# A fused attention and expert kernel: gathers spread over all eight batches, row sums on eight rows, half of a subtraction moved to GpSimd

**Trace summary.** How to read it: one execution, slowest core, us unless ns; L and a number is a source line. 1 busy time by engine, 2 the same in 40 slices (tenths; PEclk the granted TensorE clock), 3 DMA queues, 4 the chain that set the end, 5 groups by cost and what they waited for, 6 DMA issues and landing times. The chain is left out here.

```text
span 861.8 us, 16877 instructions
## 1 busy us (share of the span) xinstructions
PE 715.9 (83%) x5095; PEld 627.2 (73%) x5095; DVE 684.2 (79%) x1295; ACT 457.3 (53%) x1183; POOL 487.8 (57%) x418
## 2 busy tenths in 40 slices
PE   1711369999999997688898897988999999999993
PEld 1700158999999996567776776876888887888873
DVE  5189968757667665499999999999889888898895
ACT  1502133444444442566676665665677676776761
POOL 1100075555555550588889788787566565665651
PEclk9855589999999999899999999999999999999998
DMA  6200077999999994022222232222121111111112
GB/s 220 79 0 0 0 225 241 282 300 282 295 290 292 302 286 150 25 74 67 58 87 64 66 92 56 73 72 69 50 57 38 45 55 43 43 49 43 52 40 61
DMA packets 59854, 99.65 MB, mean 116 GB/s; under 512 B 9472, under 2 KB 35072, under 8 KB 59680
## 3 DMA queue, kind: packets, MB, share of 16 engines
q1 hardware_dynamic: 39344, 56.51, 21.0%
q0 software_dynamic: 9216, 25.18, 10.7%
q10 hardware_dynamic: 11248, 17.41, 5.4%
HBM read 77.96 MB, written 21.10 MB: 115 GB/s over the span
## 5 line engine op out<-in xcount | busy, mean ns | idle before, releaser
L761 POOL DMA_INDIRECT x_in<-xn_rows,token_of x128 | 123.9, 968 | 169.4 <-POOLq L240 80.7
L1397 POOL TENSOR_TENSOR pair_lo<-pair_f,pair_hi 128x512 fp32r<-128x512 f32 x64 | 91.0, 1421 | 81.7 <-ACT pair_hi L1241 81.2
L1211 ACT ACTIVATE w_f<-ps_s 128x1024 f32<-128x1024 f32 x64 | 65.8, 1028 | 80.7 <-PE ps_s L1071 80.7
L1381 POOL DMA_INDIRECT sh_raw<-slot_y,slots x64 | 88.8, 1388 | 33.0 <-POOLq L602 21.7
L820 DVE TENSOR_TENSOR he<-ps_gu,gate_e 64x256 f32<-64x256 f32 x128 | 54.7, 427 | 65.9 <-ACT gate_e L739 64.9
L1344 DVE TENSOR_TENSOR ot_lo<-ot_f,ot_hi 128x512 fp32r<-128x512 f32 x64 | 97.2, 1518 | 1.4 <-ACT ot_hi L1235 1.4
L1392 POOL TENSOR_TENSOR pair_f<-w_f 128x512 f32<-128x512 f32 x64 | 83.0, 1298 | 13.8 <-ACT w_f L1211 12.3
L1410 POOL TENSOR_TENSOR q_scale<-q_var,minus_half 128x4 f32<-128x4 f32 x64 | 73.1, 1143 | 28.4 <-DVE q_var L1356 27.2
L1337 DVE TENSOR_TENSOR w_lo<-w_f,w_hi 128x1024 fp32r<-128x1024 f32 x64 | 84.2, 1316 | 1.7 <-ACT w_hi L1219 1.5
L1069 PE MATMUL ps_q<-wa_hi,xs_hi 128*128 128x256 f32 x256 | 78.4, 306 | 0.0
L1174 PE MATMUL ps_acc<-wa_hi,ot_hi 128*128 128x256 f32 x256 | 71.4, 279 | 3.1 <-DVE ot_lo L1344 3.1
(11 more groups left out here) (221 smaller groups left out, 2264.7 us busy)
## 6 DMA issues: line engine op xcount, KB each, us to landing
we<-w_expert SPq DMA_DIRECT2D x128, 192.0 KB
slot_y<-y_out ACTq DMA_DIRECT2D x64, 256.0 KB, 4.7
rec_b<-rec_line SPq DMA_DIRECT2D x64, 256.0 KB, 3.3
wa_raw<-w_attn SPq DMA_DIRECT2D x16, 272.0 KB, 4.8
x_sb<-x SPq DMA_DIRECT2D x8, 256.0 KB, 5.6
xn_rows<-x_sb SPq DMA_DIRECT2D x2, 1024.0 KB, 4.8
x_in<-xn_rows,token_of POOLq DMA_INDIRECT x128
x_back<-x SPq DMA_DIRECT2D x8, 256.0 KB, 3.7
```

The costliest lines, as they stand in the source:

```text
L761: nc.gpsimd.indirect_dma_start(x_in[:, i, k, :], None, xn_rows, bass.IndirectOffsetOnAxis(token_of[:, 2 * d + k:2 * d + k + 1], 0)).then_i ...
L1381: nc.gpsimd.indirect_dma_start(picks[:, i, k, :], None, slot_y, bass.IndirectOffsetOnAxis(slots[:, at, k:k + 1], 0)).then_inc(picked_in[i] ...
L1397: nc.gpsimd.tensor_tensor(pair_lo[:, :], pair_f[:, :], pair_hi[:, :].bitcast(F32), ALU.subtract).then_inc(pair_lo_ready, 1)
```

**Timings so far.**

| What | Before |
|---|---|
| median of 3 runs | 861.73 us |
| profiled execution's own time | 863.67 us |
| its span | 861.8 us |
| granted TensorE clock, mean | 0.944 of full speed |
| PE busy | 715.9 us (83%) |
| DVE busy | 684.2 us (79%) |
| ACT busy | 457.3 us (53%) |
| POOL busy | 487.8 us (57%) |

**Computes.**

```python
xn = layernorm(x)                                  # x: 8 batches x 256 tokens x 256
s = attention(xn)                                  # 16 heads of 128, one shared k and v head
g = silu(experts(xn))                              # 64 experts, top 4 per token, and shared ones
return x + s * g

# attention
q = l2norm(...) * 4; k = l2norm(...) * 4
attn = softmax(q @ k.T);  out = layernorm((attn @ v) @ Wout) * g_out
# experts
out[n] = sum over 4 picked experts of score * expert(x[n])  +  shared(x[n])
```

**Patch.** The gathers go from two per unit in four batches to one per unit in all eight, and the weighted sums likewise; the Tanh and the last multiply follow. The row sums are laid on 8 rows of 64 instead of 4 rows of 128, so that 16 matmuls of 64 columns replace 8 of 128 and the reciprocal works on 8x64. The low part of the exponentials (w_lo) is made for key tile 0 by VectorE and for key tile 1 by GpSimd, in front of pair_lo. The core of the diff:

```diff
+        ROWS, ROW = 8, PAIR // 8
...
-        sum_rows = ps_sum[0:QT, 0:P]
+        sum_rows = ps_sum[0:ROWS, 0:ROW]
...
-                        for c in range(QT):
+                        for c in range(ROWS):
                             for w in (pair_hi, pair_lo):
-                                last = nc.tensor.matmul(sum_rows, pick_row[:, c, :], w[:, c * P:(c + 1) * P],
+                                last = nc.tensor.matmul(sum_rows, pick_row[:, c, :], w[:, c * ROW:(c + 1) * ROW],
...
                         pe.wait_ge(w_lo_ready, u - 2)
+                        pe.wait_ge(w_rest_ready, u - 2)
...
+                    if live(b, hp, 2):
+                        at, i, k = tile_of(b, hp, 2), ((hp - 2) // TOPK) % 2, (hp - 2) % TOPK
+                        dve.wait_ge(picked_in[i][k], 16 * (b + 1 if hp >= 2 else b))
...
+                        nc.vector.scalar_tensor_tensor(total[:, i, :], picks[:, i, k, :], gate_now[:, i, k:k + 1], total[:, i, :] if k else tile_rows(at),
+                                                       ALU.mult, ALU.add).then_inc(sum_step, 1)
...
-                        nc.vector.tensor_tensor(w_lo[:, i, :, :], w_f[:, :, :], w_hi[:, i, :, :].bitcast(F32), ALU.subtract).then_inc(w_lo_ready, 1)
+                        nc.vector.tensor_tensor(w_lo[:, i, 0, :], w_f[:, 0, :], w_hi[:, i, 0, :].bitcast(F32), ALU.subtract).then_inc(w_lo_ready, 1)
...
                         nc.gpsimd.tensor_tensor(pair_f[:, :], w_f[:, 0, :], w_f[:, 1, :], ALU.add).then_inc(pair_ready, 1)
-                    if mixed(b, hp, 0):
-                        fetch(b, hp, 0)
+                    if live(b, hp, 2):
+                        pool.wait_ge(w_hi_ready, u - 1)
+                        i = hp % 2
+                        nc.gpsimd.tensor_tensor(w_lo[:, i, 1, :], w_f[:, 1, :], w_hi[:, i, 1, :].bitcast(F32), ALU.subtract).then_inc(w_rest_ready, 1)
                     if live(b, hp, 2):
                         pool.wait_ge(pair_hi_ready, u - 1)
                         nc.gpsimd.tensor_tensor(pair_lo[:, :], pair_f[:, :], pair_hi[:, :].bitcast(F32), ALU.subtract).then_inc(pair_lo_ready, 1)
...
                         nc.gpsimd.tensor_tensor(q_scale[:, :], q_var[:, :], minus_half[:, 0:4], ALU.pow).then_inc(qscale_ready, 1)
-                    if mixed(b, hp, 0):
-                        fetch(b, hp, 1)
+                    if started(b):
+                        fetch(b, hp)
```

More of the change, by code:

```diff
@@ L838, in build @@
         QT = 2 * TT
-        pick_f = sbuf(attention, "pick_f", [P, QT, QT])
-        pick_row = sbuf(attention, "pick_row", [P, QT, QT], F32R)
+        ROWS, ROW = 8, PAIR // 8
+        pick_f = sbuf(attention, "pick_f", [P, ROWS, ROWS])
+        pick_row = sbuf(attention, "pick_row", [P, ROWS, ROWS], F32R)
         pick_set = sem("pick_set")
@@ L868, in build @@
         w_lo_ready = sem("w_lo_ready")
+        w_rest_ready = sem("w_rest_ready")
         pair_ready = sem("pair_ready")
@@ L887, in build @@
         gates_now = sem("gates_now")
-        picked_in = [[sem(f"picked_in{i}{h}") for h in range(2)] for i in range(2)]
+        picked_in = [[sem(f"picked_in{i}{k}") for k in range(TOPK)] for i in range(2)]
         sum_step = sem("sum_step")
@@ L923, in build @@
         pair_lo = sbuf(work, "pair_lo", [P, PAIR], F32R)
-        rec_rows = sbuf(work, "rec_rows", [QT, 2, P])
+        rec_rows = sbuf(work, "rec_rows", [ROWS, 2, ROW])
         rec_b = sbuf(work, "rec_b", [P, 2, PAIR])
@@ L942, in build @@
         ps_acc = psum(work_ps, "ps_acc", [P, TT, D])
-        sum_rows = ps_sum[0:QT, 0:P]
+        sum_rows = ps_sum[0:ROWS, 0:ROW]
         ps_kv = ps_sum[:, :].rearrange("p (t n) -> p t n", t=TT)
-        assert HP // 2 == TOPK and B == 2 * TOPK
-        MIXED = B // 2
+        assert HP == TT * TOPK
         UNITS_A = B * HP
@@ L956, in steps @@
                 for hp in range(HP):
-                    step(b, hp, True)
-            with eng.Fori(2, MIXED) as b:
+                    step(b, hp)
+            with eng.Fori(2, B) as b:
                 for hp in range(HP):
[L960 to L965, removed]
+                    step(b, hp)
             for hp in range(LATE):
-                step(B, hp, False)
+                step(B, hp)
         def live(b, hp, lag):
@@ L973, in live @@
             return 0 <= HP * b + hp - lag < UNITS_A
-        def mixed(b, hp, lag):
-            return not isinstance(b, int) or 0 <= HP * b + hp - lag < MIXED * HP
         def started(b):
@@ L995, in batch_tiles, with tile_of, tile_rows @@
             return some(b * TT, TT)
-        def tile_at(b, hp, back):
-            return some(TOPK * b + hp // 2 - back, 1)
+        def tile_of(b, hp, lag):
+            return TT * b + (hp - lag) // TOPK
+        def tile_rows(at):
+            return shared_y[:, some(at, 1), :].rearrange("p t d -> p (t d)")
         def out_moments(dve, b):
@@ L1045, in _, with step @@
             def _(sp):
-                def step(b, hp, mix):
+                def step(b, hp):
                     u = HP * b + hp
@@ L1058, in step @@
                         sp.wait_ge(rec_ready, u - 2)
-                        sp.dma_start(rec_line[i].rearrange("(c n) -> c n", c=QT), rec_rows[:, i, :]).then_inc(rec_stored[i], 16)
+                        sp.dma_start(rec_line[i].rearrange("(c n) -> c n", c=ROWS), rec_rows[:, i, :]).then_inc(rec_stored[i], 16)
                         sp.wait_ge(rec_stored[i], 16 * (HP // 2 * b + (hp - 1) // 2))
@@ L1107, in step @@
                         pe.wait_ge(pair_lo_ready, u - 2)
-                        for c in range(QT):
+                        for c in range(ROWS):
                             for w in (pair_hi, pair_lo):
-                                last = nc.tensor.matmul(sum_rows, pick_row[:, c, :], w[:, c * P:(c + 1) * P],
-                                                        start=(c == 0 and w is pair_hi), stop=(c == QT - 1 and w is pair_lo))
+                                last = nc.tensor.matmul(sum_rows, pick_row[:, c, :], w[:, c * ROW:(c + 1) * ROW],
+                                                        start=(c == 0 and w is pair_hi), stop=(c == ROWS - 1 and w is pair_lo))
                         last.then_inc(sums_done, 1)
                         pe.wait_ge(w_lo_ready, u - 2)
+                        pe.wait_ge(w_rest_ready, u - 2)
                         pe.wait_ge(w_hi_ready, u - 2)
@@ L1198, in step @@
                         keep_acc(act, b)
[L1199 to L1203, removed]
+                    if hp in (2, 6) and live(b, hp, 6):
+                        at, i = tile_of(b, hp, 6), ((hp - 6) // TOPK) % 2
+                        act.wait_ge(sum_step, TOPK * (at + 1))
+                        if live(b, hp, 14):
+                            act.wait_ge(gate_kept, at - 1)
                         nc.scalar.activation(tanh[:, i, :], total[:, i, :], ACT.Tanh, scale=0.5).then_inc(tanh_done, 1)
@@ L1209, in step @@
                             act.wait_ge(w_hi_ready, u - 2)
+                            act.wait_ge(w_rest_ready, u - 2)
                             act.wait_ge(pair_ready, u - 2)
@@ L1273, in combine @@
                 def combine(dve, b, hp):
[L1275 to L1292, removed]
@@ L1294, in step @@
-                def step(b, hp, mix):
+                    if hp % TOPK == 0 and live(b, hp, 0):
+                        at = tile_of(b, hp, 0)
+                        nc.vector.tensor_copy(gate_now[:, (hp // TOPK) % 2, :].unsqueeze(1), gates[:, some(at, 1), :]).then_inc(gates_now, 1)
+                    if hp in (3, 7) and live(b, hp, 7):
+                        at, i = tile_of(b, hp, 7), ((hp - 7) // TOPK) % 2
+                        dve.wait_ge(tanh_done, at + 1)
+                        nc.vector.scalar_tensor_tensor(tile_rows(at), tanh[:, i, :], 1.0, total[:, i, :], ALU.add, ALU.mult).then_inc(gate_kept, 1)
@@ new lines, in combine @@
+                    if live(b, hp, 2):
+                        at, i, k = tile_of(b, hp, 2), ((hp - 2) // TOPK) % 2, (hp - 2) % TOPK
+                        dve.wait_ge(picked_in[i][k], 16 * (b + 1 if hp >= 2 else b))
+                        dve.wait_ge(gates_now, at + 1)
+                        if k:
+                            dve.wait_ge(sum_step, TOPK * at + k)
+                        nc.vector.scalar_tensor_tensor(total[:, i, :], picks[:, i, k, :], gate_now[:, i, k:k + 1], total[:, i, :] if k else tile_rows(at),
+                                                       ALU.mult, ALU.add).then_inc(sum_step, 1)
@@ L1302, in step @@
                         last.then_inc(xs_ready, 1)
-                    if mix:
-                        combine(dve, b, hp)
+                    combine(dve, b, hp)
                     if hp in (1, 3) and (not isinstance(b, int) or b >= 2):
@@ L1309, in step @@
                         dve.wait_ge(out_normed, b)
-                        if mix:
-                            dve.wait_ge(gate_kept, TT * (b - 2) + i + 1)
```

(17 more changed lines are left out.)

**Effect.** Run time went up by 3.4%.

The changed kernel takes 890.37 us (median of four runs, 889.58 to 892.85); before it was 861.95 us in the same comparison. The ratio is 1.0338, 95% interval 1.0304 to 1.0372: about 28 us slower.

What follows compares the result with a forecast made beforehand. VectorE bounded attention's mixed half and TensorE the later; with TensorE and GpSimd then near 7 us, 7.5 us a unit was expected. A 16 us gain less an 11 us loss, about 5 us, gave 856 us, range 832 to 880.

Steps and rivals of the forecast that it cites:

- VectorE was to lose about 0.65 us a unit by half of w_lo: Mixed half of attention: VectorE sheds about 0.65 of w_lo's 1.39 us, part of about 1.5 us a unit.
- The prediction's rival at 882 us: GpSimd's chain and its slowing of VectorE's subtractions hold all units at 7.9 us; slower by over 0.5% had chance 0.29.
- GpSimd was to replace VectorE as a limit: Attention units: GpSimd's work sums to about 6.7 us plus some 0.3 once-a-batch work; 7.5 us expected in every unit.
- The gather was to push pair_lo: Later half of attention: gather ahead of the next pair_f delays pair_lo and TensorE's sums by part of its 1.4 us.
- The mixed half was to gain 16 us: First 32 attention units, limited by VectorE: from 8.0 to 7.5 us each, 32 x 0.5 = 16 us gained.
- The eight added matmuls: Row sums on TensorE: same columns in all, taken as 0.2 us a unit more.
- The filled hole: Later half of attention: GpSimd's wait of 2.1 us a unit for pair_hi, where the new 1.4 us subtraction fits.

**Why the prediction was wrong.**

The main cause: giving half of w_lo to GpSimd made VectorE's remaining half longer than the whole had been, and put the loss on the path to the scores. Both inputs of VectorE's subtraction lie in SBUF. It took 0.71 us when it got in ahead of GpSimd's half and up to 4.6 us when it came out behind a run of GpSimd instructions; the mean over a stretch was 2.50 to 2.54 us for 512 columns, where 1024 had taken 1.22 to 1.39. Behind it in VectorE's order stands qt_lo, the low part of q that the score matmuls read, and TensorE waited 42 us in all for qt_lo between 380 and 860 us, where it had waited 1.1. With one input of that instruction moved to PSUM, and GpSimd's work unchanged, it took 0.67 us and the kernel 846.7 us instead of 890.4. With the low parts made whole on VectorE, and the rest of the change kept, the kernel took 829.1 us.

The Trainium skill, page "SBUF — State Buffer", section "Who interferes with whom", says that a VectorE instruction with two SBUF inputs contends with a GpSimd instruction that reads SBUF. The same page of the Trainium skill, section "Summary: rules for kernel authors", says that in this case whichever issues second is blocked until the first is done. The trace agrees as to who contends: 0.67 us with one input in PSUM, 2.5 us with both in SBUF. The wait can go further than one instruction: at 704.03 us the subtraction began while pair_f ran, and it ended only 0.55 us behind the third GpSimd instruction in a row.

Point by point:

- VectorE was to lose about 0.65 us a unit by half of w_lo. This is the step that failed. The term was half of the duration that w_lo had before, by its elements; measured, VectorE's w_lo grew by 1.2 to 1.3 us a unit, ahead of qt_lo. The prediction's rival at 882 us had two parts: GpSimd's chain, and its slowing of VectorE's subtractions. The slowing is what happened, and at 890 us it cost somewhat more than the rival's price; the chain is not what held the units (next point). The trace of before had warned: ot_lo, the low part of the scaled product with v and as long as half of w_lo, took 1.52 us on average there, 1.4 to 2.9 where it came out behind pair_lo and 0.67 to 0.69 where it did not. The change took most of that from ot_lo (0.86 on average) and put it, and more, on w_lo: it is not VectorE's sum, which fell by 4 us, but the place ahead of qt_lo that made it costly.
- GpSimd was to replace VectorE as a limit, near 7 us a unit, and all units were to take 7.5 us. Its work was summed about rightly: pair_f 1.30, its half of w_lo 1.44, pair_lo 1.41, q_scale 1.19 and the gather 1.1 us make 6.4. (The forecast's 1.15 us for q_scale stands in none of the rows it names; the trace of before has 1.15 to 1.16.) A unit took 8.0 us or a little over, and GpSimd was not its limit: it waited 51 us for q_var, the variance of q, which follows qt_lo on VectorE. With VectorE's w_lo freed by an input from PSUM and GpSimd's work unchanged, a unit took 7.4 us. VectorE and TensorE had become late, and GpSimd with them.
- The gather was to push pair_lo, and so the sums, back, and cost the later half 0.35 us a unit. Without the split it did not. With w_lo whole on VectorE 22 to 23 units stand in 160 us of the later half, as before the change, and GpSimd still had about 1 us of waiting in each. The mixed half was to gain 16 us. With the split it gained next to nothing, a unit taking 8.0 us as before; without the split it too has about 23 units in 160 us. In all, the two other parts gave 33 us; with the gathers spread and nothing else changed the kernel took 834.5 us against 861.4, a gain of 27.
- The eight added matmuls were to cost 0.2 us a unit. Sixteen of 64 columns start 0.03 us apart, eight of 128 started 0.06 apart: the sums take the same time. The eight rows with their shorter reciprocal, 0.54 us instead of 0.94, were worth 5 to 6 us by the medians, which the noise doesn't make certain.

The filled hole deserves a word. GpSimd did wait 2.1 us a unit for pair_hi before, and the new subtraction fits there in time. But that hole was also when VectorE made w_lo: of the 32 units after 620 us 27 have a w_lo that meets no GpSimd instruction, and all 27 took 1.20 us. Filling it joined three GpSimd instructions into one run, and VectorE's instruction that fell within the run came out behind it.

The lower clock is part of the loss, as a follower. From the windows of the changed kernel around one late qt_lo (us; busy of PE, PEld, DVE, ACT, POOL; clock; DMA share; GB/s):

```profile
446.00:448.00 2.00, 0.85 (x8) 0.65 (x6) 2.00 (x2) 1.07 (x7) 1.43 (x2) 1.00 0.58 113
448.00:450.00 2.00, 1.35 (x4) 1.15 (x5) 1.96 (x7) 0.00 (x0) 0.66 (x1) 0.80 0.45 150
450.00:452.00 2.00, 2.00 (x20) 1.55 (x19) 1.40 (x6) 0.85 (x1) 1.53 (x2) 0.50 0.03 8
452.00:454.00 2.00, 2.00 (x11) 1.63 (x11) 1.79 (x3) 1.24 (x2) 1.74 (x2) 0.85 0.25 67
454.00:456.00 2.00, 2.00 (x20) 2.00 (x19) 1.19 (x3) 1.72 (x5) 1.26 (x2) 1.00 0.24 89
```

TensorE stood 1.80 us before the score matmul at 448.65 us, and the granted clock then went to 0.50, the level of 1.2 GHz, for the window at 450. Over the twelve 40 us windows from 380 to 860 us the mean was 0.96, where it was 0.99 before; the difference over 480 us is about 15 us of full-speed work. That is an estimate, and a high one, of its share of the loss, since it takes TensorE for the limit all the time. Not every such wait was followed by a fall: after the one at 708.64 us it stayed at 1.00. A good clock alone does not bring the time back: with pair_lo moved ahead of GpSimd's half, the waits for qt_lo were gone and the clock was 1.00 in all twelve windows, yet the kernel took 886.9 us, since the next exponential waited 90 us in all for GpSimd to be done with the single buffer of exponentials. The run with an input from PSUM, whose w_lo holds other values, had 1.00 in the eleven windows to 820 us as well; since the run with pair_lo first, which has the right values, had it too, the other values are not needed to explain that clock.

What stays open: of the 61 us that the split costs, taking away the contention on VectorE's half gave back 44. The other 17 were not taken apart; in that run ot_lo was held off in w_lo's place and took 2.17 us, against 1.19 with w_lo whole on VectorE, which is the first suspect.

**What to carry to other kernels.**

Before moving elementwise work from VectorE to GpSimd, look at which VectorE instructions with two SBUF operands will run beside it, and price them as if they ended behind the whole run of GpSimd instructions (24 of 64 did here, and the mean was 2.5 us for 0.7), not at their lone duration. Then ask what stands behind each of them in VectorE's order: a delay nearly as long cost 44 us less behind qt_lo than ahead of it. Idle time of GpSimd can be what lets VectorE run at speed, and a buffer that both read is held until the slower is done. A change of several parts may hide a gain in a loss: here the spread of the gathers alone gave 27 us while the split took 61.

**What the runs showed of the hardware.**

The time for which a VectorE instruction is held off shows in the profile as busy time, not as a wait: the same 128x512 subtraction is recorded with 0.71, about 2.5 and 3.95 us. A spread of durations for one shape is the mark to look for. The same happens the other way round: GpSimd's half took 1.27 to 1.32 us in the middle of its run and 1.73 to 1.78 us where VectorE's had come first.

Whether VectorE's instruction took 2.5 or 3.8 us went with a pause of GpSimd. In the group of 2.24 to 2.50 us pair_lo began 0.02 to 0.11 us or more after GpSimd's half had ended, and VectorE's instruction got in between; in the group of 3.74 to 4.62 us pair_lo's record began 0.04 to 0.07 us before the half's ended, and VectorE waited on. Why a gap that small is enough is not shown.
